# Row maxima in the scores' units, one slot ahead, with queries two head pairs ahead

## The chip, the cores and the metric

One Trainium2 chip, all 8 cores, each with one element of the batch; no core talks to another. The metric is the device time of the slowest core in microseconds, the median of several executions.

## What is computed

A gated cross-attention layer and a gated mixture-of-experts layer, in float32:

```python
# per batch element: x (256, 128), ctx (1601, 128); 16 heads of 64
q = layernorm(x) @ Wq + bq;  k = ctx @ Wk + bk;  v = ctx @ Wv + bv
probs = softmax(q / 8 @ k.T)                       # 256 x 1601 for each head
x = x + tanh(g_xattn) * ((probs @ v) @ Wo + bo)
y = layernorm(x)
logits = y @ Wr * routing_bias                     # 7 routed experts, the best 2 weighted by sigmoid
x = x + tanh(g_ffn) * (expert_shared(y) + sum(w_e * expert_e(y)))
# expert(y) = (silu(y @ Wg) * (y @ Wu)) @ Wd, hidden width 352
```

## The kernel before, in words

Every engine's queue is written out by hand, and semaphores order the engines. Queries, keys and scores are kept as two float32r parts, high and low; ScalarE makes the high part from a PSUM bank (`queries_hi`, `keys_hi`), VectorE then the low part (`queries_lo`, `keys_lo`), and three matmuls stand for one product.

Work goes by head pairs, j = 0 to 7. In each pair the 1601 keys (1602 with padding) fall into 7 units, u = 0 to 6, six of 256 keys and one of 65; one unit is one slot of the loop. In slot (j, u) TensorE issues S = `scores(j, u)`: for each head of the pair one bank, to which a matmul with a row of ones first brings minus the row maximum (`mrow`), then the three-part products with keys in the partitions. ScalarE takes the exponentials (L473) into a ring of four buffers, GpSimd adds them into `den` (L384 to L395; in the last pair VectorE does), and TensorE multiplies them by the values one slot later (`weighted_values`, L991). Once a pair, at u = 2, TensorE sums the denominators of the pair before (L1002) and projects its output (L1011), and VectorE adds it to `x1`.

The maximum has to be known before a pair's scores. So M = `maxima(j + 1, i)` computes high-part scores of the next pair with queries in the partitions, eight steps i, for four key chunks of about 402 columns (`CHUNKS`) and two tiles of queries; each step fills one bank for each head, and VectorE reduces each bank (`chunk_maximum`, L606). They are spread over slots 1 to 5 by `MAX_IN`. At u = 5 `row_maximum` joins them; at u = 6 TensorE transposes them (`transpose_maxima`, L952) and VectorE's `maximum_rows` (L618) writes `mrow`, for which S(j + 1, 0) waits. In its queue for u = 6 that comes after `expert_lo`.

In between lie the small jobs: queries of pair j + 1 and key chunks 0 and 1 in slot 0, chunks 2 and 3 in slots 1 and 2 (L880), the value groups of the next four heads in slots 3 to 6 (L880), and in pairs 2 to 5 the split of the expert weights: `expert_hi` on ScalarE (L485, L486) and `expert_lo` on VectorE (L653, L654), both in slots 3 and 5. SyncE loads expert weights once `sum_crow` (a bias row, in slot (1, 4)) is done.

PSUM has eight banks. S, M, the transposed context (`transpose_ctx`) and two prologue jobs take R's five in turn, small jobs W's two in turn, and the weighted values have the last. A job waits until the job that had its bank five (or two) turns ago has been read. `bank_order` lists the jobs as TensorE issues them, and `FIRST` is the part of that list for the prologue, which transposes the context, makes pair 0's queries, keys and maxima and the first values.

Of the kernel before, what the change touches and what calls it, by code (L numbers as in the profile page):

```python
# [11 lines left out]
P = 128  # L12
B, SQ, D = 8, 256, 128
SK = 1601
# [13 lines left out]
CHUNKS = [(0, 402, 402), (402, 402, 402), (804, 400, 400), (1204, SKE - 1204, SK - 1204)]  # L28
# [9 lines left out]
NMAX = NC * QT  # L38
# [12 lines left out]

MAX_IN = {1: (0,), 2: (1, 2), 3: (3, 4), 4: (5, 6), 5: (7,)}
EXPERT_IN = {(j, u): 2 * (j - 2) + (u == 5) for j in range(2, 6) for u in (3, 5)}


def value_group(j, u):

    if u < 3 or j // 2 + 1 >= H // QH:
        return None
    g = u - 3 if j % 2 == 0 else u + 1  # L60
    return (j // 2 + 1, g) if g < NV else None


def small_jobs(j, u):

    jobs = []
    if j + 1 < NP:
        if u == 0:
            jobs += [("q", j + 1), ("K", j + 1, 0), ("K", j + 1, 1)]
        if u in (1, 2):  # L70
            jobs.append(("K", j + 1, u + 1))
    if u == 2 and j:
        jobs += [("den", j - 1), ("o", j - 1)]
    if value_group(j, u):
        jobs.append(("V", *value_group(j, u)))
    if (j, u) == (1, 4):
        jobs.append("crow")
    if u == NU - 1 and j + 1 < NP:
        jobs.append(("mT", j + 1))
    return jobs  # L80


FIRST = ["xnT", "bias", ("ctx", 0), ("q", 0), ("K", 0, 0), ("ctx", 1), ("K", 0, 1), ("M", 0, 0), ("M", 0, 1), ("ctx", 2), ("K", 0, 2),
         ("M", 0, 2), ("M", 0, 3), ("ctx", 3), ("K", 0, 3), ("M", 0, 4), ("V", 0, 0), ("M", 0, 5), ("V", 0, 1), ("M", 0, 6), ("V", 0, 2),
         ("M", 0, 7), ("V", 0, 3), ("V", 0, 4), ("V", 0, 5), ("mT", 0), ("V", 0, 6)]

# [27 lines left out]
def build(nc, x, ctx, g_xattn, g_ffn, Wq, bq, Wk, bk, Wv, bv, Wo, bo,  # L114
# [48 lines left out]
    qT = sb("qT", [P, 2, 2, SQ], F32R, attn_only)  # L163
    cmax = sb("cmax", [P, 2, QT, 2, NC], F32, attn_only)
# [78 lines left out]
    def freed_by(key):  # L243
# [4 lines left out]
        if kind == "M":  # L248
            return max_done, 2 * (NMAX * key[1] + key[2]) + key[3] + 1
# [173 lines left out]
    def _(act):  # L423
# [69 lines left out]
        queries_hi(0)  # L493
        keys_hi(0, 0)
        for g in range(1, 4):
            context_hi(g)
            keys_hi(0, g)
        for g in range(NV):
            copy_values(0, g)

        for j in range(NP):
            for u in range(NU):
                exponentials(j, u)
                if u == 0 and j:
                    copy_o(j - 1)
# [49 lines left out]
    def _(dve):  # L555
# [46 lines left out]
        def chunk_maximum(j, i):  # L602
            c, qt = i // QT, i % QT
            for h in range(2):
                dve.wait_ge(row_done[h], ROW_AT[("M", j, i)] + 1)
                dve.tensor_reduce(cmax[:, j % 2, qt, h, c:c + 1], r_bank(("M", j, i, h))[:, 0:CHUNKS[c][2]], AX.X, ALU.max).then_inc(max_done, 1)  # L606

        def row_maximum(j):

            dve.wait_ge(max_done, 2 * NMAX * (j + 1))  # L610
# [79 lines left out]
        chunk_maximum(0, 2)  # L690
        chunk_maximum(0, 3)
        context_lo(3)
        keys_lo(0, 3)
        for i in range(4, NMAX):
            chunk_maximum(0, i)
        row_maximum(0)
        maximum_rows(0)

        for j in range(NP):
            for u in range(NU):  # L700
                if j == NP - 1 and u >= 2:
                    add_last_probabilities(u - 1)
                if j + 1 < NP:
                    for i in MAX_IN.get(u, ()):
                        chunk_maximum(j + 1, i)
                    if u == 5:
                        row_maximum(j + 1)
                    if u == 0:
                        queries_lo(j + 1)
                        keys_lo(j + 1, 0)  # L710
                        keys_lo(j + 1, 1)
                    if u in (1, 2):
                        keys_lo(j + 1, u + 1)
# [3 lines left out]
                if (j, u) == (1, 4):  # L717
# [3 lines left out]
                if u == NU - 1 and j + 1 < NP:  # L721
                    maximum_rows(j + 1)
# [151 lines left out]
    def _(pe):  # L874
# [61 lines left out]
        def maxima(j, i):  # L936

            c, qt = i // QT, i % QT
            at, n, _ = CHUNKS[c]
            banks = [r_for(("M", j, i, h)) for h in range(2)]  # L940
            pe.wait_ge(q_hi, j + 1)
            pe.wait_ge(k_hi, NC * j + c + 1)
            for h in range(2):
                rows = half_rows(h)
                pe.matmul(banks[h][:, 0:n], qT[rows, j % 2, 0, qt * P:(qt + 1) * P], kT[rows, j % 2, 0, at:at + n],  # L945
                          start=True, stop=True).then_inc(row_done[h], 1)
# [8 lines left out]
        def scores(j, u):  # L955
# [4 lines left out]
            if u == 0:  # L960
                pe.wait_ge(q_lo, j + 1)
                pe.wait_ge(k_lo, NC * (j + 1))
                pe.wait_ge(m_row, j + 1)
                pe.wait_ge(zeros, 3)
            for h in range(2):
                rows = half_rows(h)
                pe.matmul(banks[h][0:w, 0:m * SQ], ones_r[rows, 0:w], mrow[rows, j % 2, 0:m * SQ], start=True, stop=False, skip_group_check=True)  # L967
            for i in range(m):
                at = (t0 + i) * P
                for s, r in PASSES:  # L970
                    for h in range(2):
                        rows = half_rows(h)
                        last = pe.matmul(banks[h][0:w, i * SQ:(i + 1) * SQ], kT[rows, j % 2, s, at:at + w], qT[rows, j % 2, r, :],  # L973
# [74 lines left out]
        transpose_ctx(3)  # L1048
# [7 lines left out]
        maxima(0, 7)  # L1056
        values(0, 3)
        values(0, 4)
        values(0, 5)
        transpose_maxima(0)  # L1060
        values(0, 6)

        for j in range(NP):
            for u in range(NU):
                scores(j, u)
                if j + 1 < NP:
                    for i in MAX_IN.get(u, ()):
                        maxima(j + 1, i)
# [130 lines left out]
```

## Time and profile before

| | us |
|---|---|
| median of 3 runs | 315.44 (315.2 to 318.0) |
| the profiled execution | 314.54 |
| its span, slowest core (0) | 312.7 |
| spans of the eight cores | 309.1 to 312.7 |
| mean granted clock of TensorE, core 0 | 0.929 of full speed |
| TensorE, VectorE, ScalarE, GpSimd busy | 258.1, 171.0, 130.8, 126.9 |

The span runs from the first to the last instruction of a core. Busy time is the union of an engine's instructions; it doesn't tell which engine holds up the others. S(0, 0) begins at 34.99 us, S(7, 0) at 256.26; what follows is the last pair, and then the experts' layer.

### The profile page before, as it was taken

How to read it: one execution, taken by the hardware profiler on the slowest of the kernel's cores; microseconds unless marked ns; L12 is line 12 of the kernel's file. 1: busy time of each engine (PE TensorE's matmuls, PEld its weight loads, DVE VectorE, ACT ScalarE, POOL GpSimd, SP SyncE). 2: the span in 40 equal slices, each digit the busy share in tenths (PEclk: the TensorE clock that was granted, in tenths of full speed). 3: DMA queues.
4: the chain of work that ended last, by engine and by line, in shares of the span. 5: the costliest groups of instructions: out<-in, count | busy, mean ns of one | idle time of the engine just before them, and what ended most of it. 6: DMA issues, size and time to landing. Idle time of an engine off the chain costs nothing.

```text
span 312.7 us, 5376 instructions; the slowest of 8 cores (309.1 to 312.7 us)
## 1 busy us (share of the span) xinstructions
PE 258.1 (83%) x2003; PEld 190.3 (61%) x2003; DVE 171.0 (55%) x356; ACT 130.8 (42%) x258; POOL 126.9 (41%) x92
## 2 busy tenths in 40 slices
PE   5849898887988877987779877987689789989996
PEld 4626665665655655665446645665356557589995
DVE  2374356236526574356735584366725633746975
ACT  2312553463345244524434243524434224506673
POOL 5491065794673436054524436145516380000000
PEclk9956999999999999599968998799959999979999
DMA  5860000000050012100220022000000000000000
GB/s 141 222 98 2 0 3 0 1 2 1 2 138 2 0 48 59 33 2 0 71 70 2 1 63 66 12 2 0 0 2 0 2 0 3 0 2 1 2 2 17
DMA packets 11368, 8.39 MB, mean 27 GB/s; under 512 B 1534, under 2 KB 10960, under 8 KB 11344
## 3 DMA queue, kind: packets, MB, share of 16 engines
q1 hardware_dynamic: 11024, 7.92, 10.1%
q8 instruction: 17, 0.28, 0.4%
q10 hardware_dynamic: 320, 0.14, 0.2%
q14 instruction: 7, 0.06, 0.1%
HBM read 7.92 MB, written 0.13 MB: 26 GB/s over the span
## 4 chain that ended last, share of the span: by engine, by line
PE 64%; DVE 18%; ACT 8%; issue 4%; POOL 3%; DMA 1%; ACTq 0%; DVEq 0%
PE W L880 14%; PE PV L991 13%; PE R L973 11%; PE R L967 7%; PE R L1119 5%; PE R L945 4%; DVE cmax L606 4%; DVE w_spare L654 4%; PE W L1011 3%; POOL den L387 3%; DVE w_spare L653 3%; ACT probs L473 2%; PE PV L1022 2%; DVE kT L599 2%; ACT kT L453 2%
## 5 line engine op out<-in xcount | busy, mean ns | idle before, releaser
L387 POOL TENSOR_TENSOR den<-den,probs 128x1024 f32<-128x1024 f32 x28 | 66.4, 2370 | 64.2 <-ACT probs L473 64.0
L473 ACT ACTIVATE probs<-R 128x512 f32<-128x512 f32 (+1 forms) x112 | 57.2, 562 | 77.9 <-PE R L973 77.8
L606 DVE TENSOR_REDUCE cmax<-R 128x1 f32<-128x402 f32 (+2 forms) x128 | 66.7, 568 | 15.5 <-PE R L945 14.4
L991 PE MATMUL PV<-probs,vs 128*64 128x256 f32 (+1 forms) x416 | 58.9, 402 | 0.1
L973 PE MATMUL R<-qT,kT 64*128 64x256 f32 (+1 forms) x624 | 48.7, 288 | 0.0
L973 PEld LDWEIGHTS R<-qT,kT 64*128 64x128 f32 (+1 forms) x624 | 47.2, 193 | 2.0
L967 PE MATMUL R<-mrow,ones_r 64*128 64x512 f32 (+1 forms) x112 | 27.9, 492 | 18.6 <-DVE mrow L618 13.7
L384 POOL TENSOR_TENSOR den<-probs 128x1024 f32<-128x1024 f32 x7 | 16.7, 2382 | 56.0 <-ACT probs L473 56.0
L599 DVE SCALAR_TENSOR_TENSOR kT<-W,bcol,kT 128x402 fp32r<-128x402 f32 (+2 forms) x32 | 20.3, 634 | 34.7 <-ACT kT L453 34.6
L880 PE MATMUL W<-ctxT,wk_s 128*128 128x402 f32 (+2 forms) x96 | 31.0, 441 | 9.7 <-DVE ctxT L588 6.5
L945 PE MATMUL R<-kT,qT 64*128 64x402 f32 (+2 forms) x128 | 25.7, 397 | 14.5 <-DVE cmax L606 9.5
L991 PEld LDWEIGHTS PV<-probs,vs 128*64 128x64 f32 (+1 forms) x416 | 25.3, 138 | 17.6 <-issue 6.5
L453 ACT ACTIVATE kT<-W,bcol 128x402 fp32r<-128x402 f32 (+2 forms) x32 | 19.1, 597 | 36.8 <-PE W L880 36.8
L459 ACT ACTIVATE vs<-W 128x512 f32<-128x512 f32 (+1 forms) x28 | 15.9, 567 | 36.4 <-PE W L880 36.2
L880 PEld LDWEIGHTS W<-ctxT,wk_s 128*128 128x128 f32 x96 | 19.4, 234 | 19.1 <-issue 12.6
L967 PEld LDWEIGHTS R<-mrow,ones_r 64*128 64x128 f32 (+1 forms) x112 | 10.8, 184 | 31.6 <-issue 27.3
L880 PE MATMUL W<-wv_s,ctxT 128*128 128x256 f32 (+1 forms) x156 | 26.8, 309 | 0.5 <-ACT vs L459 0.5
L880 PEld LDWEIGHTS W<-wv_s,ctxT 128*128 128x128 f32 (+1 forms) x156 | 21.0, 195 | 10.0 <-issue 9.2
L945 PEld LDWEIGHTS R<-kT,qT 64*128 64x128 f32 x128 | 13.1, 193 | 21.3 <-issue 13.3
L593 DVE SCALAR_TENSOR_TENSOR qT<-W,bcol,qT 128x256 fp32r<-128x256 f32 x8 | 3.9, 484 | 28.4 <-ACT qT L448 28.4
L653 DVE TENSOR_TENSOR w_spare<-w_raw,w_spare 128x960 fp32r<-128x960 f32 x7 | 8.6, 1233 | 16.0 <-ACT w_spare L486 16.0
L1119 PE MATMUL R<-xnT,w_spare 128*128 128x256 f32 (+1 forms) x102 | 13.2, 279 | 0.0
(136 smaller groups left out, 293.0 us busy)
## 6 DMA issues: line engine op xcount, KB each, us to landing
w_raw<-in_L_ffn_routed_gate SPq DMA_DIRECT2D x7, 176.0 KB, 2.4
w_raw<-in_L_ffn_routed_up SPq DMA_DIRECT2D x7, 176.0 KB, 2.5
wo<-in_L_xattn_Wo SPq DMA_DIRECT2D x2, 512.0 KB, 9.8
w_raw<-in_L_ffn_routed_down SPq DMA_DIRECT2D x14, 64.0 KB, 2.3
ctx_raw<-in_ctx SPq DMA_DIRECT2D x3, 256.0 KB, 6.0
wq_raw<-in_L_xattn_Wq SPq DMA_DIRECT2D x1, 448.0 KB, 8.5
wk_raw<-in_L_xattn_Wk SPq DMA_DIRECT2D x1, 448.0 KB, 8.8
wv_raw<-in_L_xattn_Wv SPq DMA_DIRECT2D x1, 384.0 KB, 7.3
```

Source lines behind the costliest of these rows:

```text
L387: pool.tensor_tensor(den[:, j % 2], den[:, j % 2], probs[:, U % RING], ALU.add).then_inc(den_added, 1)
L453: act.activation(kT[:, j % 2, 0, at:at + n], w_bank(("K", j, c))[:, 0:n], ACT.Identity, bias=bcol[:, BK + j:BK + j + 1]).then_inc(k_hi, 1)
L473: act.activation(probs[0:n, U % RING, h, 0:m * SQ], r_bank(("S", j, u, h))[0:n, 0:m * SQ], ACT.Exp).then_inc(exp_done, 1)
L599: dve.scalar_tensor_tensor(kT[:, j % 2, 1, at:at + n], w_bank(("K", j, c))[:, 0:n], bcol[:, BK + j:BK + j + 1], kT[:, j % 2, 0, at:at + n] ...
L606: dve.tensor_reduce(cmax[:, j % 2, qt, h, c:c + 1], r_bank(("M", j, i, h))[:, 0:CHUNKS[c][2]], AX.X, ALU.max).then_inc(max_done, 1)
L653: dve.tensor_tensor(w[:, 1, full], w_raw[:, k, full], w[:, 0, full].bitcast(F32), ALU.subtract)
L880: last = pe.matmul(o, stationary(s), moving(m), start=start and i == 0, stop=stop and i == 2)
L945: pe.matmul(banks[h][:, 0:n], qT[rows, j % 2, 0, qt * P:(qt + 1) * P], kT[rows, j % 2, 0, at:at + n], start=True, stop=True).then_inc(row_ ...
L967: pe.matmul(banks[h][0:w, 0:m * SQ], ones_r[rows, 0:w], mrow[rows, j % 2, 0:m * SQ], start=True, stop=False, skip_group_check=True)
L973: last = pe.matmul(banks[h][0:w, i * SQ:(i + 1) * SQ], kT[rows, j % 2, s, at:at + w], qT[rows, j % 2, r, :], start=False, stop=(s, r) == P ...
L991: last = pe.matmul(PV[side * DH:(side + 1) * DH, h * SQ:(h + 1) * SQ], vs[0:w, q % 2, kt, a, :], probs[0:w, U % RING, h, i * SQ:(i + 1) * ...
L1119: last = pe.matmul(o[0:n, :], expert(e)[:, s, part * HID + at:part * HID + at + n], xnT[:, m, :], start=(i == 0), stop=(i == 2))
```

## The change

Key chunks become 512, 512, 512 and 66 columns. The maxima of the next pair are taken unit by unit as the scores are: `maxima(j, u)` puts both query tiles of one unit side by side into one bank for each head (four matmuls of 256 columns), and `unit_maximum` reduces a bank as two rows at once. In slot (j, u) the maxima of unit u + 1 of the next pair are taken, and in slot 6 those of unit 0 of the pair after that. For that the queries are made two pairs ahead (slot 4, a third buffer), and chunk 0 of the keys too (slot 5); chunks 1, 2 and 3 of the next pair's keys are in slots 0, 1 and 3. Scores wait for each key chunk's low part by itself, where they had waited for all four in slot 0.

In a slot TensorE now issues S, M, keys, denominators and projection, queries, transposed maxima, values, and the weighted values last. On VectorE `maximum_rows` leads slot 6. Value groups are in slots 1, 3, 4 and 6 of even pairs and 3, 4 and 6 of odd ones. `expert_hi` is in slots 2 and 5, `expert_lo` in 3 and 6; `sum_crow` moves to slot (1, 5). The prologue transposes the context parts earlier, takes pair 0's maxima by units, and makes pair 1's queries, its first key chunk and its first maxima.

```diff
-CHUNKS = [(0, 402, 402), (402, 402, 402), (804, 400, 400), (1204, SKE - 1204, SK - 1204)]
+CHUNKS = [(0, BANK), (BANK, BANK), (2 * BANK, BANK), (3 * BANK, SKE - 3 * BANK)]
...
-MAX_IN = {1: (0,), 2: (1, 2), 3: (3, 4), 4: (5, 6), 5: (7,)}
-EXPERT_IN = {(j, u): 2 * (j - 2) + (u == 5) for j in range(2, 6) for u in (3, 5)}
+EXPERT_IN = {(j, u): 2 * (j - 2) + (u == 5) for j in range(2, 6) for u in (2, 5)}
+EXPERT_LO_IN = {(j, u + 1): e for (j, u), e in EXPERT_IN.items()}
+VALUES_IN = ((1, 3, 4, 6), (3, 4, 6))
...
+def keys_in(j, u):
+    at = {0: (j + 1, 1), 1: (j + 1, 2), 3: (j + 1, 3), 5: (j + 2, 0)}.get(u)
+    return at if at and at[0] < NP else None
+def maxima_in(j, u):
+    at = (j + 1, u + 1) if u + 1 < NU else (j + 2, 0)
+    return at if at[0] < NP else None
...
+        def unit_maximum(j, u):
+            w = SK - UNITS[u][0] * P if u == NU - 1 else 2 * P
             for h in range(2):
-                dve.wait_ge(row_done[h], ROW_AT[("M", j, i)] + 1)
-                dve.tensor_reduce(cmax[:, j % 2, qt, h, c:c + 1], r_bank(("M", j, i, h))[:, 0:CHUNKS[c][2]], AX.X, ALU.max).then_inc(max_done, 1)
+                dve.wait_ge(row_done[h], ROW_AT[("M", j, u)] + 1)
+                dve.tensor_reduce(cmax[:, j % 2, :, h, u], r_bank(("M", j, u, h)).rearrange("p (t k) -> p t k", t=QT)[:, :, 0:w], AX.X,
+                                  ALU.max).then_inc(max_done, 1)
...
         context_lo(0)
         queries_lo(0)
+        context_lo(1)
         keys_lo(0, 0)
-        context_lo(1)
+        context_lo(2)
         keys_lo(0, 1)
-        chunk_maximum(0, 0)
-        chunk_maximum(0, 1)
-        context_lo(2)
+        context_lo(3)
+        unit_maximum(0, 0)
+        unit_maximum(0, 1)
         keys_lo(0, 2)
...
         row_maximum(0)
+        queries_lo(1)
+        keys_lo(1, 0)
         maximum_rows(0)
+        unit_maximum(1, 0)
...
+                if u == NU - 1 and j + 1 < NP:
+                    maximum_rows(j + 1)
+                if maxima_in(j, u):
+                    unit_maximum(*maxima_in(j, u))
+                if u == 5 and j + 1 < NP:
+                    row_maximum(j + 1)
+                if keys_in(j, u):
+                    keys_lo(*keys_in(j, u))
                 if u == 2 and j:
                     denominators(j - 1)
                     accumulate(j - 1)
+                if u == 4 and j + 2 < NP:
+                    queries_lo(j + 2)
...
-                if (j, u) in EXPERT_IN:
-                    expert_lo(EXPERT_IN[(j, u)])
-                if u == NU - 1 and j + 1 < NP:
-                    maximum_rows(j + 1)
+                if (j, u) in EXPERT_LO_IN:
+                    expert_lo(EXPERT_LO_IN[(j, u)])
...
+            for t in range(QT):
+                for h in range(2):
+                    rows = half_rows(h)
+                    last = pe.matmul(banks[h][:, t * SQ:t * SQ + n], qT[rows, j % 3, 0, t * P:(t + 1) * P], kT[rows, j % 2, 0, at:at + n],
+                                     start=True, stop=True)
...
                 scores(j, u)
+                if maxima_in(j, u):
+                    maxima(*maxima_in(j, u))
+                if keys_in(j, u):
+                    keys(*keys_in(j, u))
+                if u == 2 and j:
+                    sum_probabilities(j - 1)
+                    project(j - 1)
+                if u == 4 and j + 2 < NP:
+                    queries(j + 2)
+                if u == NU - 1 and j + 1 < NP:
+                    transpose_maxima(j + 1)
+                if value_group(j, u):
+                    values(*value_group(j, u))
...
                 if u:
                     weighted_values(j, u - 1)
                 elif j:
                     weighted_values(j - 1, NU - 1)
```

## Rows read from the trace of the kernel before

**Rows 1.** Windows, core 0: length, busy of each engine (instructions), clock, DMA share, GB/s.
```profile
0.00:34.00 34.00, 24.32 (x106) 18.30 (x106) 15.59 (x35) 10.16 (x20) 15.97 (x33) 0.80 0.46 106
...
90.60:125.00 34.40, 26.92 (x233) 19.32 (x235) 19.50 (x34) 14.62 (x28) 17.31 (x12) 1.00 0.11 28
125.00:160.00 35.00, 27.78 (x210) 19.15 (x212) 19.75 (x34) 14.13 (x27) 15.08 (x7) 0.89 0.13 36
```

**Rows 2.** Waits of TensorE, 90.6 to 125: in total, times, longest.
```profile
PE R L967 <- DVE mrow L618: 3.2, 2, 2.3
PE R L945 <- DVE cmax L606: 1.3, 2, 0.6
PE R L967 <- DVE cmax L606: 1.2, 1, 1.2
PE R L945 <- issue: 1.0, 1, 1.0
PE W L880 <- DVE qT L593: 0.9, 1, 0.9
PE W L1011 <- DVE kT L599: 0.6, 1, 0.6
```

**Rows 3.** Windows of one microsecond, core 0, columns as in rows 1.
```profile
126.00:127.00 1.00, 1.00 (x6) 1.00 (x5) 0.00 (x0) 0.75 (x2) 0.00 (x0) 0.50 0.24 66
```

**Rows 4.** Timeline, VectorE and then GpSimd: start, length, instruction.
```profile
112.35 2.45 DVE L654 TENSOR_TENSOR w_first<-w_raw,w_first 96x128 fp32r<-96x128 f32 x1
...
112.28 2.36 POOL L387 TENSOR_TENSOR den<-den,probs 128x1024 f32<-128x1024 f32 x1 [2.30 <-ACT probs L473]
```

**Rows 5.** Timeline of TensorE: start, length, instructions, [idle before].
```profile
34.99 0.50 PE L967 MATMUL R<-mrow,ones_r 64*128 64x512 f32 x2
...
58.01 0.33 PE L967 MATMUL R<-mrow,ones_r 64*65 64x256 f32 x2
...
58.62 1.08 PE L991 MATMUL PV<-probs,vs 128*64 128x256 f32 x8
...
60.46 0.38 PE L952 MATMUL W<-ident,nmax 128*128 128x128 f32 x2
61.82 0.50 PE L967 MATMUL R<-mrow,ones_r 64*128 64x512 f32 x2 [0.98 <-DVE mrow L618]
...
90.83 0.51 PE L967 MATMUL R<-mrow,ones_r 64*128 64x512 f32 x2 [0.98 <-DVE mrow L618]
...
98.45 0.51 PE L967 MATMUL R<-mrow,ones_r 64*128 64x512 f32 x2
...
99.49 0.34 PE L945 MATMUL R<-kT,qT 64*128 64x402 f32 x2
...
100.85 1.08 PE L991 MATMUL PV<-probs,vs 128*64 128x256 f32 x8
101.86 0.82 PE L880 MATMUL W<-ctxT,wk_s 128*128 128x398 f32 x3
102.52 0.95 PE L1002 MATMUL W<-ones,den 128*128 128x2 f32 x8
104.03 1.16 PE L1011 MATMUL W<-wo,o_sb 128*128 128x128 f32 x8 [0.56 <-DVE kT L599]
...
108.53 0.98 PE L880 MATMUL W<-wv_s,ctxT 128*128 128x256 f32 x6
...
123.78 0.50 PE L967 MATMUL R<-mrow,ones_r 64*128 64x512 f32 x2 [2.26 <-DVE mrow L618]
...
256.26 0.50 PE L967 MATMUL R<-mrow,ones_r 64*128 64x512 f32 x2 [0.98 <-DVE mrow L618]
```

**Rows 6.** The tile cmax: durations in ns, min/median/max, first and last start, shapes.
```profile
L606 DVE TENSOR_REDUCE cmax<-R x128: 551/567/579, 16.1 to 252.8; 128x1 f32<-128x402 f32 x64, 128x1 f32<-128x400 f32 x32, 128x1 f32<-128x397 f32 x32
```

**Rows 7.** Waits of TensorE, 0 to 34.
```profile
PE W L880 <- DVE ctxT L588: 6.5, 3, 2.7
```

**Rows 8.** Window in the experts' layer, core 0, columns as in rows 1.
```profile
283.00:308.00 25.00, 25.00 (x215) 24.81 (x214) 20.65 (x62) 17.48 (x41) 0.00 (x0) 1.00 0.01 2
```

More of the change, by code:

```diff
@@ L248, in freed_by @@
         if kind == "M":
-            return max_done, 2 * (NMAX * key[1] + key[2]) + key[3] + 1
+            return max_done, 2 * (NU * key[1] + key[2]) + key[3] + 1
         if kind == "ctx":
@@ L493, in _ @@
         queries_hi(0)
+        context_hi(1)
         keys_hi(0, 0)
[L495 to L498, printed above, removed]
+        context_hi(2)
+        keys_hi(0, 1)
+        context_hi(3)
+        keys_hi(0, 2)
+        keys_hi(0, 3)
+        for g in range(3):
+            copy_values(0, g)
+        queries_hi(1)
+        copy_values(0, 3)
+        keys_hi(1, 0)
+        for g in range(4, NV):
             copy_values(0, g)
@@ L503, in _ @@
                 exponentials(j, u)
+                if keys_in(j, u):
+                    keys_hi(*keys_in(j, u))
+                if u == 4 and j + 2 < NP:
+                    queries_hi(j + 2)
+                if value_group(j, u):
+                    copy_values(*value_group(j, u))
                 if u == 0 and j:
@@ L702, in _ @@
                     add_last_probabilities(u - 1)
[L703 to L713, printed above, removed]
+                if u == NU - 1 and j + 1 < NP:
[4 more added lines that the diff above has]
+                    row_maximum(j + 1)
+                if keys_in(j, u):
+                    keys_lo(*keys_in(j, u))
                 if u == 2 and j:
@@ L934, in values, with maxima @@
             last.then_inc(v_ps, 1)
[L936 to L940, printed above, removed]
+        def maxima(j, u):
+            t0, m = UNITS[u]
+            at, n = t0 * P, SKE - t0 * P if u == NU - 1 else 2 * P
+            banks = [r_for(("M", j, u, h)) for h in range(2)]
             pe.wait_ge(q_hi, j + 1)
[L942 to L946, printed above, removed]
+            pe.wait_ge(k_hi, NC * j + u // 2 + 1)
+            for t in range(QT):
[3 more added lines that the diff above has]
+                                     start=True, stop=True)
+                    if t == QT - 1:
+                        last.then_inc(row_done[h], 1)
         def transpose_maxima(j):
@@ L972, in scores @@
                         rows = half_rows(h)
-                        last = pe.matmul(banks[h][0:w, i * SQ:(i + 1) * SQ], kT[rows, j % 2, s, at:at + w], qT[rows, j % 2, r, :],
+                        last = pe.matmul(banks[h][0:w, i * SQ:(i + 1) * SQ], kT[rows, j % 2, s, at:at + w], qT[rows, j % 3, r, :],
                                          start=False, stop=(s, r) == PASSES[-1], skip_group_check=True)
@@ L1055, in _ @@
         values(0, 2)
-        maxima(0, 7)
+        queries(1)
         values(0, 3)
+        keys(1, 0)
         values(0, 4)
+        transpose_maxima(0)
         values(0, 5)
-        transpose_maxima(0)
+        maxima(1, 0)
         values(0, 6)
```

104 lines of the change are left out of this document (38 added, 66 removed).

## The prediction

> **What bounds the kernel now.** I read the stages first. The steady pairs last 34 to 35 us, and of the engines TensorE is the busiest, but with 27 to 28 us only; in the later of the two stages its granted clock is 0.89 as well [rows 1]. So TensorE's queue is the thing to follow. Then what TensorE waited for in such a pair: 3.2 us for VectorE's `mrow`, 2.5 for its `cmax` reductions, 0.9 for the low part of `qT`, 0.6 for that of `kT`, and 1.0 "issue" at a maxima matmul; 8.2 us in all, 1.0 of it the wait that ends the pair before [rows 2]. The dear one is the `mrow` wait at the pair's end, 2.26 us before 123.78 [rows 5]. A little later the clock stands at 0.50, the 1.2 GHz level [rows 3], for about 7 us, so the wait costs some 3 us beyond itself. Pairs 0, 1 and 6 end in waits of 1.0 and show no drop. So the loop is bound by TensorE's work and by what VectorE's queue order makes it wait.
>
> Why `mrow` is late: at u = 6 VectorE has `expert_lo` ahead of `maximum_rows`, and its small second instruction stands behind GpSimd's addition into `den`: the row of slot 4 shows 2.45 us for 128 columns, ending 0.15 us after that addition [rows 4].
>
> **TensorE's work in one pair**, as distances between starts [rows 5]. Full unit of scores 98.45 to 99.49 = 1.04, short one 58.01 to 58.62 = 0.61: 6 x 1.04 + 0.61 = 6.85. Weighted values 100.85 to 101.86 = 1.01, short one about 0.6: 6.65. A key chunk 0.66 (101.86 to 102.52) to 0.82, four of them 2.9. A value group 0.98 less an overlap of 0.07: 0.92, 3 or 4 a pair, 3.2. Queries half of that (three matmuls of 256 columns for six), 0.46. Denominators 0.9, projection 1.1. Transposed maxima 0.3.
>
> **The change, part by part.**
> *Maxima.* Removed: 8 steps of two 402-column matmuls (0.34 each, 0.27 with the overlap), 2.2 us. Added: 6 units of four 256-column matmuls, the scores' own shape, 12 of which take 0.69 of a unit's 1.04: 0.23 each; and a short one, at most half of the eight 2-column matmuls that take 0.95, between 0.1 and 0.48. Sum 1.5. On VectorE 16 reductions of 402 columns (median 567 ns [rows 6]) become 12 of 512 elements and 2 of 130. The two-row shape is not in the trace. From below 0.53 each (no dearer than now, less the overlap), from above 0.72 (567 x 512/402); I take 0.65, nearer the upper end, as the elements are 1.27 times as many. Sum about 8.3, as now.
> *Keys and values.* Chunks of 512, 512, 512 and 66 have the same columns, and value groups only change slots: 0.
> *Rings of banks.* A slot now takes two row banks for S, then two for M. M's second bank needs the first reduction of the slot before; S needs only reductions two slots back. A plain slot lasts 1.04 + 0.23 + 0.95 + 1.01 = 3.2 us; M is ready at 1.4, reduced at 2.7, and that bank is wanted at 4.3 (its first half is free at 2.1). So the `cmax` and "issue" waits (3.5 us) go.
> *Queries two pairs ahead.* K(j+1,1) no longer stands behind `queries_lo` in the two-bank ring: 0.9 goes. `keys_lo(.,2)` now ends a slot before the projection: 0.6 goes. What `queries_lo` holds up next is K(j+2,0) in slot 5.
> *End of a pair.* `maximum_rows` leads VectorE's slot 6, and TensorE has V (0.92) and weighted values (1.01) behind the transposes. From the transposes to the next S takes 61.82 - 60.46 = 1.36, now covered by 0.3 + 1.9. Without V, in pair 6, 1.3 lies there and up to 0.3 is waited. What is late next: M(j+2,0) is reduced after `mrow`, then comes `expert_lo`; the next reduction then ends just before its bank is wanted.
> *Expert parts.* The high part goes a slot earlier (from 3 to 2), the low part a slot behind its high part (3 and 6). In slot 3 it starts beside an addition into `den`. If both its instructions wait for one (2.4 us each, and a microsecond of work between, about 6), M(j+1,5)'s reduction and `queries_lo` come late and hold TensorE 1.0 and 0.9 us in slot 5; if none waits, 0. The row shows the second one waiting, so I take 1.2. The expert weights' transfers, released by `sum_crow` a slot later, still have three slots before ScalarE wants them; hidden.
> *Prologue.* TensorE waits 6.5 us for low parts of `ctxT` [rows 7], queued on VectorE behind reductions; now they come ahead of the first maxima. But q(1), K(1,0) and M(1,0) come in, 0.46 + 0.95 + 0.23 = 1.6. S(0,0) begins at 34.99 now. Ends: 34.99 + 1.6 - 6.5 = 30.1 if every wait goes, 36.6 if none does. TensorE will still wait there for banks that reductions free; I take 32.0, with 4.6 of the 6.5 gone.
>
> **The sum.** Pair 2 lasts 123.78 - 90.83 = 32.95 us [rows 5]; its pieces, with maxima at 2.2 and four V, come to 25.0 and its own waits to 7.2. Of the 0.7 left over for hand-overs I keep 0.5 in each pair.
> - Pair 0 (no denominators, six weighted values, four V): 6.85 + 6.06 + 2.9 + 0.46 + 3.7 + 0.3 + 1.5 + 0.5 = 22.3.
> - Pair 1 (three V, the bias row 0.2): 6.85 + 6.65 + 2.9 + 0.46 + 2.76 + 2.0 + 0.3 + 1.5 + 0.2 + 0.5 = 24.1.
> - Pairs 2 to 5: 6.85 + 6.65 + 2.9 + 0.46 + 3.2 + 2.0 + 0.3 + 1.5 + 0.5 = 24.4, with the stall 25.6; four are 102.4.
> - Pair 6 (three key chunks, no V, no queries): 6.85 + 6.65 + 2.0 + 2.0 + 0.3 + 1.3 + 0.5 + 0.3 = 19.9.
>
> That is 168.7 from S(0,0) to S(7,0), against 256.26 - 34.99 = 221.3 now. Pair 7 and the experts' layer stay: 312.7 - 256.26 = 56.4. Span 32.0 + 168.7 + 56.4 = 257.1. The profiled execution took 314.54 us with a span of 312.7, so 1.84 lies around it: 258.9. It was 0.9 under the median of 315.44, so I forecast **260 us**.
>
> **Rivals.**
> *A. A new stall brings the low clock back once in each of pairs 2 to 5.* For it: an idle stretch of 2.3 us did so. Against: those of 1.0 did not. It costs 4 x (0.7 more waiting + 3.3) = 16: 276 us. Chance 0.12.
> *B. VectorE becomes the bound of the expert pairs.* It is busy 19.5 us in the stage of pair 2 [rows 1], 76% of 25.6, and waits in order in each slot for `keys_hi` or M. At one more microsecond lost in half of the slots a pair is 28 us: 4 x 2.4 = 10, so 270 us. Against: slots 0, 1 and 4 to 6 have room. Chance 0.12.
> *C. A lower clock for dense work on all cores.* Every TensorE is now 97% busy for 170 us. Against: from 283 to 308 us it is busy 25.00 of 25 us at a granted 1.00 [rows 8], and the other cores 23.0 to 25.0, also at 1.00. Were four fifths granted in the loop, its 160 us of work would take 40 more: 300 us. Chance 0.05. The Trainium skill ("TensorE: Matmul & The Clock Gate", Seeing it yourself) says that once three cores of a die run dense matmuls, a current limit takes the die to 13/16 of the clock; by that rule 160 us become 197 and the forecast 297. The dense stretch of this trace does not agree with it.
> *D. The other side: in every slot M(s) waits for a reduction.* If reductions of M and the work queued among them outlast a slot, TensorE idles in each, and the clock falls to 1.2 GHz for long stretches, as it did over the prologue (0.80 on average [rows 1]). There work takes up to twice as long. The loop's gain is 53 us, so it decides once a third of its 160 us of work runs at that level; all of it would give 420 us. The 1.6 us in hand in each slot speak against it. Chance 0.02.
> *E. The small terms miss:* no stall in slot 3 (-4.8), a prologue that gains nothing (+3). 254 to 266 us, inside the forecast.
>
> **The numbers.** Forecast with E 0.69, A 0.12, B 0.12, C 0.05, D 0.02. Low end: no stall and a prologue of 30.1 give 253. The high end takes in B and A and stops short of C: 280. One per cent is about what a measurement of this kernel tells from no change. Faster by over 1%: nearly all but D, 0.97; within 1%: 0.01; slower: 0.02.
>
> **What would show it.** Right: S(j+1,0) follows the weighted values with no `mrow` wait over 0.3 us; granted clock 1.00 from the prologue's end through pair 6; no TensorE wait for `cmax` but in slot 5 of pairs 2 to 5; pairs of 22, 24, 25 to 26 and 20 us; S(0,0) at 32. Wrong: a clock under 1 in the loop (A, C), VectorE over 90% busy with TensorE waiting in most slots (B), reductions over 720 ns, S(0,0) after 35 us.

## The result and the profile after

| | before | after |
|---|---|---|
| median, us | 315.88 | 253.32 (252.41 to 254.12) |
| ratio of the times | | 0.801, 95% interval 0.796 to 0.806 |
| profiled execution and its span | 314.54, 312.7 | 253.4, 251.6 |
| S(0, 0) and S(7, 0) begin | 34.99, 256.26 | 32.46, 195.11 |
| S(7, 0) to the end of the span | 56.4 | 56.5 |

Some 62 us went. The forecast was 260, with 253 at its low end; the ratio times the 315.44 us that the forecast started from is 252.6, just below that end. Some executions run slower on one die at a lower granted clock; the ratios leave them out, the medians don't. The page of the changed kernel (busy time and share; then the granted clock in 40 slices):

```profile
PE 240.0 (95%) x2099; PEld 185.3 (74%) x2099; DVE 174.4 (69%) x340; ACT 129.1 (51%) x258; POOL 128.8 (51%) x92
...
PEclk9995999999999999999999999999999999799999
```

TensorE is at 95% where it was at 83%, and of the dips of its clock (stretches at a granted 0.50) one is left in the prologue and one in front of the experts' layer. The stages, columns as in [rows 1], then TensorE's timeline, and its prologue waits for `cmax` and for the low part of `ctxT` (6.5 us in [rows 7]):

```profile
0.00:32.46 32.46, 26.01 (x132) 20.86 (x133) 17.43 (x37) 11.38 (x22) 16.05 (x33) 0.89 0.51 111
...
78.44:103.06 24.62, 24.62 (x230) 18.38 (x231) 18.31 (x32) 14.66 (x28) 14.88 (x11) 1.00 0.19 46
103.06:126.69 23.63, 23.63 (x224) 17.18 (x222) 19.64 (x33) 13.83 (x27) 15.05 (x8) 1.00 0.18 46
```

```profile
32.46 0.50 PE L987 MATMUL R<-mrow,ones_r 64*128 64x512 f32 x2
...
54.43 0.50 PE L987 MATMUL R<-mrow,ones_r 64*128 64x512 f32 x2
...
78.44 0.51 PE L987 MATMUL R<-mrow,ones_r 64*128 64x512 f32 x2 [0.21 <-issue]
...
97.98 0.31 PE L963 MATMUL R<-kT,qT 64*128 64x66 f32 x4
98.22 0.97 PE L897 MATMUL W<-ctxT,wk_s 128*128 128x512 f32 x3
...
100.97 0.44 PE L972 MATMUL W<-ident,nmax 128*128 128x128 f32 x2
...
102.04 1.08 PE L1011 MATMUL PV<-probs,vs 128*64 128x256 f32 x8
103.06 0.50 PE L987 MATMUL R<-mrow,ones_r 64*128 64x512 f32 x2
...
195.11 0.50 PE L987 MATMUL R<-mrow,ones_r 64*128 64x512 f32 x2 [0.16 <-issue]
```

```profile
PE R L963 <- DVE cmax L622: 1.6, 2, 0.9
...
PE R L963 <- DVE ctxT L604: 0.6, 1, 0.6
```

These are the rows of core 4, the slowest; over the eight cores S(0, 0) begins between 31.1 and 33.1 us. Pairs 0 to 6 last 21.97, 24.01, 24.62, 23.63, 24.62, 23.62 and 20.18 us. In pairs 2 and 3, as in nearly all, TensorE is busy for the whole length; there is no wait for `mrow` at S(3, 0) (2.26 in [rows 5]), and the clock is at 1.00, the 2.4 GHz level, in every stage of the loop. The loop has become TensorE's work and almost nothing else: of the waits of TensorE between S(0, 0) and S(7, 0) of the kernel before, 39.6 us in all, 0.4 us is left.

```profile
PE R L967 <- DVE mrow L618: 13.7, 7, 3.1
PE R L945 <- DVE cmax L606: 9.5, 15, 0.6
PE R L945 <- issue: 5.1, 6, 1.0
PE R L967 <- DVE cmax L606: 5.0, 4, 1.2
PE W L1011 <- DVE kT L599: 3.4, 6, 0.6
PE W L880 <- DVE qT L593: 2.9, 3, 1.0
```

The pieces that the forecast took from [rows 5] held: 23.9 of work for a pair of 2 to 5, 24.1 measured with the hand-overs in it.

VectorE, and then GpSimd, in slots 2 to 4 of pair 2, and the group of the long two-row reductions (busy, mean ns | idle before):

```profile
88.14 1.98 DVE L644 TENSOR_SCALAR rden<-drec,tg 128x4 f32<-128x4 f32 x1
...
92.64 2.86 DVE L670 TENSOR_TENSOR w_first<-w_raw,w_first 128x960 fp32r<-128x960 f32 x1
95.42 0.28 DVE L671 TENSOR_TENSOR w_first<-w_raw,w_first 96x128 fp32r<-96x128 f32 x1
95.63 1.27 DVE L622 TENSOR_REDUCE cmax<-R 128x2 f32<-128x512 f32 x2
96.82 0.47 DVE L609 SCALAR_TENSOR_TENSOR qT<-W,bcol,qT 128x256 fp32r<-128x256 f32 x1
```

```profile
87.74 2.36 POOL L398 TENSOR_TENSOR den<-den,probs 128x1024 f32<-128x1024 f32 x1 [1.60 <-ACT probs L484]
92.10 2.39 POOL L398 TENSOR_TENSOR den<-den,probs 128x1024 f32<-128x1024 f32 x1 [2.00 <-ACT probs L484]
95.79 2.38 POOL L398 TENSOR_TENSOR den<-den,probs 128x1024 f32<-128x1024 f32 x1 [1.30 <-ACT probs L484]
```

```profile
L622 DVE TENSOR_REDUCE cmax<-R 128x2 f32<-128x512 f32 x96 | 61.4, 683 | 18.8 <-PE R L963 18.7
```

The two-row reduction takes 683 ns, and two of them 1.27, so they start 0.6 apart: the forecast said 0.65. VectorE's small `rden` now takes 1.98 us and ends with GpSimd's addition (90.10); `expert_lo`'s first instruction, at 92.64, ends at 95.50, 1.0 us after the addition of 92.10 does, and the second one goes through in 0.28, before GpSimd's next addition begins at 95.79. The reduction of M(3, 5) starts at 95.63 and `queries_lo` ends at 97.29; TensorE asks for what they free at 97.98 and 98.22. Nothing waits.

### The profile page after: what moved, and what is told of

It reads as the page before. It is cut to its first block, busy times and chain, and to the rows that moved or that the text cites. A ratio compares the mean times of both kernels' runs of the same rounds, so it can differ in the third digit from the quotient of the medians.

```text
span 251.6 us, 5536 instructions; the slowest of 8 cores (249.2 to 251.6 us)
## 1 busy us (share of the span) xinstructions
PE 240.0 (95%) x2099; PEld 185.3 (74%) x2099; DVE 174.4 (69%) x340; ACT 129.1 (51%) x258; POOL 128.8 (51%) x92
## 3 DMA queue, kind: packets, MB, share of 16 engines
q1 hardware_dynamic: 11024, 7.92, 13.3%
## 4 chain that ended last, share of the span: by engine, by line
PE 91%; DVE 5%; ACT 1%; DMA 1%; issue 1%; POOL 0%; DVEq 0%; ACTq 0%
PE PV L1011 20%; PE W L897 19%; PE R L993 14%; PE R L987 9%; PE R L1137 6%; PE R L963 5%; PE W L1031 3%; PE W L1022 3%; PE PV L1042 2%; PE PV L1169 2%; PE W L1169 1%; PE W L972 1%; DMA x<-in_x 1%; DVE cmax L622 1%; PE W L1137 1%; DVE kT L615 1%
## 5 line engine op out<-in xcount | busy, mean ns | idle before, releaser
L622 DVE TENSOR_REDUCE cmax<-R 128x2 f32<-128x512 f32 (+1 forms) x112 | 65.4, 627 | 28.3 <-PE R L963 28.3
L398 POOL TENSOR_TENSOR den<-den,probs 128x1024 f32<-128x1024 f32 x28 | 66.6, 2377 | 33.2 <-ACT probs L484 32.3
L993 PEld LDWEIGHTS R<-qT,kT 64*128 64x128 f32 (+1 forms) x624 | 43.7, 181 | 2.0
L897 PE MATMUL W<-ctxT,wk_s 128*128 128x512 f32 (+1 forms) x96 | 27.9, 400 | 0.0
L615 DVE SCALAR_TENSOR_TENSOR kT<-W,bcol,kT 128x512 fp32r<-128x512 f32 (+1 forms) x32 | 20.2, 630 | 10.7 <-ACT kT L464 10.7
L963 PE MATMUL R<-kT,qT 64*128 64x256 f32 (+1 forms) x224 | 23.2, 285 | 2.2 <-DVE cmax L622 1.6
L470 ACT ACTIVATE vs<-W 128x512 f32<-128x512 f32 (+1 forms) x28 | 15.8, 566 | 12.2 <-PE W L897 11.9
L464 ACT ACTIVATE kT<-W,bcol 128x512 fp32r<-128x512 f32 (+1 forms) x32 | 19.1, 596 | 4.7 <-PE W L897 4.6
L963 PEld LDWEIGHTS R<-kT,qT 64*128 64x128 f32 x224 | 17.9, 191 | 3.8 <-DVE cmax L622 2.1
L897 PEld LDWEIGHTS W<-ctxT,wk_s 128*128 128x128 f32 x96 | 15.3, 193 | 4.6
L1137 PE MATMUL R<-xnT,w_spare 128*128 128x256 f32 (+1 forms) x102 | 13.2, 279 | 0.0
L670 DVE TENSOR_TENSOR w_spare<-w_raw,w_spare 128x960 fp32r<-128x960 f32 x7 | 13.1, 1874 | 0.0
L406 POOL TENSOR_TENSOR den<-den 128x512 f32<-128x512 f32 x7 | 12.8, 1831 | 0.5
```

What stands on the lines that cost most here:

```text
L398: pool.tensor_tensor(den[:, j % 2], den[:, j % 2], probs[:, U % RING], ALU.add).then_inc(den_added, 1)
L464: act.activation(kT[:, j % 2, 0, at:at + n], w_bank(("K", j, c))[:, 0:n], ACT.Identity, bias=bcol[:, BK + j:BK + j + 1]).then_inc(k_hi, 1)
L615: dve.scalar_tensor_tensor(kT[:, j % 2, 1, at:at + n], w_bank(("K", j, c))[:, 0:n], bcol[:, BK + j:BK + j + 1], kT[:, j % 2, 0, at:at + n] ...
L622: dve.tensor_reduce(cmax[:, j % 2, :, h, u], r_bank(("M", j, u, h)).rearrange("p (t k) -> p t k", t=QT)[:, :, 0:w], AX.X, ALU.max).then_in ...
L897: last = pe.matmul(o, stationary(s), moving(m), start=start and i == 0, stop=stop and i == 2)
L963: last = pe.matmul(banks[h][:, t * SQ:t * SQ + n], qT[rows, j % 3, 0, t * P:(t + 1) * P], kT[rows, j % 2, 0, at:at + n], start=True, stop= ...
```

## Experiments

All times are medians; the kernel before measured 316.8, 316.4 and 317.1 us beside the three groups of runs, and the changed kernel, run again beside the last group, 255.66 with a ratio of 0.802 (0.798 to 0.806). In the differences below, the ratio of an altered form of the changed kernel is set against 0.8015, halfway between that kernel's two ratios, and that of an altered form of the kernel before against 1; the difference is multiplied by 316.8.

**1. `maximum_rows` ahead of the second expert part, in the kernel before.**

```diff
-                if (j, u) in EXPERT_IN:
+                if (j, u) in EXPERT_IN and u != 5:
                     expert_lo(EXPERT_IN[(j, u)])
                 if u == NU - 1 and j + 1 < NP:
                     maximum_rows(j + 1)
+                if u == NU - 1 and (j, 5) in EXPERT_IN:
+                    expert_lo(EXPERT_IN[(j, 5)])
```

> The kernel before with one move on VectorE: in pairs 2 to 5 the low part of slot 5's expert weights stands behind maximum_rows in slot 6, not ahead of it. Theory (the end-of-pair wait is VectorE's queue order, and the wait brings the clock down): the four waits for mrow fall from 2.3 to 3.1 us to the 1.0 us that pairs 0, 1 and 6 show, and the stretches at a granted 0.50 behind them go; 4 x (1.7 + 3.3) = 20 us, so about 296 us. Rival (the low clock comes from something else in these pairs): only the waits go, 4 x 1.7 = 7, so about 309 us. Rival (mrow is late for another reason): 316 us.

301.16 us, ratio 0.950 (0.947 to 0.953): 15.8 us less. Its waits for `mrow` and `qT` (in total, times, longest) and a window over pairs 2 to 6:

```profile
PE R L969 <- DVE mrow L618: 6.9, 7, 1.0
...
PE W L882 <- DVE qT L593: 6.6, 7, 1.0
...
116.00:256.00 140.00, 115.43 (x1004) 80.54 (x1001) 86.51 (x153) 61.90 (x120) 67.82 (x32) 1.00 0.09 24
```

The waits fell from 13.7 to 6.9 us, as expected, and the granted clock over 116 to 256 us is 1.00 where the kernel before had 0.90. 15.8 - 6.8 leaves 9.0 for four vanished dips, 2.25 net for each, not 3.3. But the wait for `qT`, 0.9 us in a pair, comes back in four pairs (2.9 us before, 6.6 here): behind a dip TensorE was late itself and did not wait there. With these 3.7 us the four dips cost 12.7 us of work, 3.2 each. The kernel before shows both prices by itself: pair 3 lasts 34.6 us on six cores and 32.6 on cores 5 and 6, where no dip follows the same wait of 2.3 us, and where there is the wait of 0.9. The cause is shown; what was missed in the expectation is that a dip hides a wait.

Why `mrow` is late at u = 6 of pair 2, in the kernel before (VectorE's timeline):

```profile
120.50 1.16 DVE L653 TENSOR_TENSOR w_spare<-w_raw,w_spare 128x960 fp32r<-128x960 f32 x1 [2.37 <-ACT w_spare L486]
121.58 1.35 DVE L654 TENSOR_TENSOR w_spare<-w_raw,w_spare 96x128 fp32r<-96x128 f32 x1
122.86 0.68 DVE L618 CAST mrow<-W 128x512 fp32r<-128x512 f32 x1
```

`expert_lo` is the last job of slot 5 in VectorE's queue. It starts late, as VectorE waits 2.37 us for ScalarE's `expert_hi`; its second instruction then takes 1.35 us, where that of slot 4 in [rows 4] took 2.45.

**2. The reverse, in the changed kernel:** `expert_lo` of slot 6 ahead of `maximum_rows`.

```diff
+                if u == NU - 1 and (j, u) in EXPERT_LO_IN:
+                    expert_lo(EXPERT_LO_IN[(j, u)])
                 if u == NU - 1 and j + 1 < NP:
                     maximum_rows(j + 1)
...
-                if (j, u) in EXPERT_LO_IN:
+                if u != NU - 1 and (j, u) in EXPERT_LO_IN:
                     expert_lo(EXPERT_LO_IN[(j, u)])
```

> The changed kernel with the low part of an expert's weights ahead of maximum_rows in slot 6 of pairs 2 to 5, as it was before. Theory: mrow comes some 2 us later than now (it ends at 102.1, TensorE asks for it at 103.06), so TensorE waits about 1.3 us at each of four pair ends and the clock stays up: 253 + 5 = 258 us. Rival (any end-of-pair wait brings the clock down): 253 + 4 x 4.6 = 271 us. Rival (the order is of no account once values and weighted values cover the wait): 253 us.

267.25 us, ratio 0.843 (0.841 to 0.846), 13.2 us more. TensorE's waits at the four pair ends, and the clock from pair 2 on:

```profile
PE R L989 <- DVE mrow L635: 8.4, 4, 2.3
...
78.00:200.00 122.00, 113.57 (x1000) 83.07 (x998) 91.71 (x140) 62.30 (x119) 67.32 (x35) 0.94 0.13 33
```

The waits are 1.9 to 2.3 us, 8.4 in all, not 1.3 each, and the clock does fall, though not behind every one. On core 1, the slowest, pairs 3, 4 and 6 have a granted clock of 0.88, 0.94 and 0.92 and last 3.0, 1.5 and 1.5 us longer by it: with the waits 14.4 us, all that the loop grew by on this core. Behind the wait of 1.9 us that ends pair 2 there is a dip on three of the eight cores, behind the one that ends pair 4 on none. Longer than expected: `expert_lo`'s two instructions take 1.78 and 1.35 us there (100.92 to 103.97), beside GpSimd's additions, where 1.16 and 0.28 are their times alone. That the order makes `mrow` late held; the size of the waits and "the clock stays up" did not, and the result lies between the theory and the rival of 271.

**3 and 4. Extra work on VectorE in slot 3 of pairs 2 to 5,** two and four reductions. (A tile for their results, and a wait for `wo` ahead of the loop, are added too.)

```diff
+                if u == 3 and 2 <= j <= 5:
+                    for i in range(2):      # four in the second kernel
+                        dve.tensor_reduce(extra[:, 4 * (NU * j + u) + i:4 * (NU * j + u) + i + 1], wo2[:, 0:8, :].rearrange("p h d -> p (h d)"), AX.X, ALU.max)
```

> The changed kernel with two reductions of 1024 columns from SBUF more on VectorE (about 1.1 us each) behind the expert's low part in slot 3 of pairs 2 to 5; their results are used nowhere. Theory (slot 3 has about 1 us in hand, which is why the stall of 1.2 us that was forecast did not come): queries_lo ends 2.3 us later, at 99.6 instead of 97.3, against 98.2 at which TensorE asks for its bank; a stall of about 1.4 us in four pairs, 259 us. Rival (VectorE's delays are covered by the ring of banks whatever they are): 253 us. Rival (there is no slack, the forecast stall was absent because VectorE's work was shorter than thought): the full 4 x 2.3 = 9, 262 us.

> As the run with two extra reductions, but with four, about 4.5 us on VectorE in slot 3 of pairs 2 to 5. Theory: beyond the slack every microsecond counts, so 2.3 us a pair more than with two: 259 + 9 = 268 us, and with idle stretches of TensorE of 2 us or more the granted clock falls behind some of them, up to 4 x 3.3 more: 268 to 281 us. Rival (all covered): 253 us.

258.93 us, ratio 0.816 (0.813 to 0.819), 4.6 more; and 276.7 us, ratio 0.873 (0.871 to 0.875), 22.7 more. TensorE's waits in slot 5 of pair 2, with two and then with four, and two windows of three microseconds from the latter:

```profile
99.62 0.41 PE L968 MATMUL R<-kT,qT 64*128 64x66 f32 x4 [0.49 <-issue]
100.56 0.96 PE L902 MATMUL W<-ctxT,wk_s 128*128 128x512 f32 x3 [0.53 <-DVE qT L610]
```

```profile
99.77 0.63 PE L968 MATMUL R<-kT,qT 64*128 64x66 f32 x4 [2.75 <-issue]
100.71 1.65 PE L902 MATMUL W<-ctxT,wk_s 128*128 128x512 f32 x3 [0.31 <-DVE qT L610]
```

```profile
97.00:100.00 3.00, 0.25 (x5) 0.26 (x4) 3.00 (x4) 1.08 (x2) 1.73 (x2) 0.87 0.33 58
100.00:103.00 3.00, 2.69 (x11) 1.62 (x13) 1.30 (x6) 0.60 (x2) 0.64 (x1) 0.50 0.00 0
```

Two reductions take 2.25 us and bring 1.02 of waiting in each of four pairs, and these pairs last 1.3 to 1.4 us longer; so slot 3 has about 1 us in hand (0.9 to 1.2). Four bring 3.06 in a pair, 12.2 in all, and the clock falls after each: 22.7 - 12.2 = 10.5, or 2.6 a dip; on core 7, whose rows these are, the last dip is the shorter (a clock of 0.94 over its pair, 0.89 over the others). Waits of 0.49 and 0.53 us left the clock alone, one of 2.75 did not. So VectorE's stalls in slot 3 are real beyond the slack, as both theories had it, and the changed kernel stays below it.

**5 and 6. The maxima by units alone,** in the kernel before, at their old places (`MAX_IN = {1: (0,), 2: (1, 2), 3: (3,), 4: (4, 5), 5: (6,)}`, chunks of 512, `maxima` and `unit_maximum` of the changed kernel with a `qT` of two buffers); and the same with the edit of experiment 1.

> The kernel before with the maxima taken by the scores' units (seven steps of four 256-column matmuls, key chunks of 512, one reduction of two rows of 256 for each bank) and nothing else moved: they stay in slots 1 to 5 and expert_lo stays ahead of maximum_rows. Theory (the tiling itself gives 0.7 us of TensorE a pair, and one of the three waits for a second step in a slot goes): 7 x 1.3 = 9 us less, about 307 us. Rival (the tiling is what makes the loop free of waits): 290 us or less. Rival (no gain, TensorE's time only turns into waiting): 316 us.

> The kernel before with the maxima by units and with maximum_rows ahead of the second expert part, the two edits together. Theory (they add up): 301 - 9 = 292 us; the 39 us from there to the changed kernel then come from what is moved one slot and one pair ahead and from the prologue. Rival (the units only pay once the order is right): 280 us or less.

311.4 us, ratio 0.981 (0.975 to 0.986), 6 less; and 296.7 us, ratio 0.937 (0.934 to 0.941), 20 less. The two add up, within the intervals. The units' TensorE waits, in the first of the two:

```profile
PE R L971 <- DVE mrow L619: 13.3, 7, 2.9
PE R L947 <- issue: 9.4, 14, 0.9
```

The tiling leaves the end-of-pair waits where they were (13.3 us of 13.7) and 9.4 us at the maxima, where there were 14.6. With 7 times 0.7 less work that would make 10 us; 6 came. Pair by pair, where both kernels have the same dips, it is 0.9 to 1.5 us less, 9 in all; against that stand more dips (one in pair 1 on cores 1 and 4, behind waits of 1.0, 0.8 and 0.6 us) and a later S(0, 0), 34.3 to 38.5 us over the eight cores for 33.5 to 35.6. The other 43 us, from 296.7 to the changed kernel, are from what is moved. Experiments 7, 8 and 9 undo three of these moves one by one; the rest (queries two pairs ahead, the slots of keys and maxima) was not taken apart.

**7. Unit 0 of the next pair's maxima in slot 0,** not a slot and a pair early.

```diff
-    at = (j + 1, u + 1) if u + 1 < NU else (j + 2, 0)
-    return at if at[0] < NP else None
+    return [] if j + 1 >= NP or u + 1 == NU else [(j + 1, 0), (j + 1, 1)] if u == 0 else [(j + 1, u + 1)]
...
```

> The changed kernel with the maxima of unit 0 of the next pair taken in slot 0 beside those of unit 1, not one slot ahead in slot 6 of the pair before. Theory: slot 0 then takes six row banks, and the last waits for the exponential of the same slot's scores, about 0.5 us in seven pairs; 253 + 3.5 = 257 us. Rival (what VectorE has to do in slots 6 and 0 is what the early unit protects: two units' reductions behind an expert's low part hold up slot 1): 253 + 3.5 + 4 x 2 = 265 us. Rival (no matter): 253 us.

260.34 us, ratio 0.823 (0.820 to 0.826), 6.7 more. Its first wait is the one expected:

```profile
PE R L960 <- ACT probs L482: 3.4, 6, 0.6
```

3.4 us in six waits. The other 3 us have no wait that names them and stay open; they are spread evenly, as each of the seven pairs lasts 0.8 to 1.1 us longer. A rival of 12 us for VectorE's queue is out.

**8. The weighted values right behind the maxima in the slot.**

```diff
                 if maxima_in(j, u):
                     maxima(*maxima_in(j, u))
+                if u:
+                    weighted_values(j, u - 1)
+                elif j:
+                    weighted_values(j - 1, NU - 1)
...
-                if u:
-                    weighted_values(j, u - 1)
-                elif j:
-                    weighted_values(j - 1, NU - 1)
```

> The changed kernel with the weighted values right behind the maxima in TensorE's slot, as they were before, and keys, values and transposed maxima last. Theory (the weighted values at the end cover the way from the transposed maxima to the next scores): with only V behind the transposes 0.4 us of 1.36 is uncovered, and keys come 1 us later in their slot, so M(j+2,0) waits some 0.3; about 0.7 us in seven pairs, 258 us. Rival (the order in the slot is free): 253 us. Rival (keys' low parts pile up on VectorE): over 262 us.

261.65 us, ratio 0.828 (0.825 to 0.831), 8.4 more, where the theory had about 5 and the last rival over 9:

```profile
PE R L987 <- DVE mrow L635: 5.0, 7, 1.2
...
PE R L963 <- ACT kT L464: 1.3, 5, 0.3
```

Seven waits for `mrow`, 5.0 us, and five for the early keys, 1.3; the other 2 us have no wait that names them. The place of the weighted values is what covers the end of a pair, and it is worth more than was reckoned: 0.7 us a pair, not 0.4.

**9. The prologue in the old order:** each `context_lo(g)`, `context_hi(g)` and `transpose_ctx(g)` behind the keys, and on VectorE the reductions, of the chunk ahead of it.

```diff
-        context_lo(1)
         keys_lo(0, 0)
-        context_lo(2)
+        context_lo(1)
         keys_lo(0, 1)
-        context_lo(3)
         unit_maximum(0, 0)
         unit_maximum(0, 1)
+        context_lo(2)
         keys_lo(0, 2)
         unit_maximum(0, 2)
         unit_maximum(0, 3)
+        context_lo(3)
         keys_lo(0, 3)
...
```

> The changed kernel with the prologue's context parts, first keys and first maxima in the order of before (each context part behind the reductions of the chunk ahead of it); the early queries, keys and maxima of pair 1 stay. Theory: the waits for low parts of ctxT (6.5 us before, 0.6 now) come back, S(0,0) begins near 36 us instead of 32.5, and the loop and the rest stay: 257 us. Rival (the prologue is bound by the reductions, in whatever order): 253 us.

262.95 us, ratio 0.828 (0.824 to 0.831), 8.2 more. The wait for `ctxT`, S(0, 0), and the clock over 40 slices:

```profile
PE W L897 <- DVE ctxT L604: 7.2, 3, 2.9
...
39.22 0.51 PE L987 MATMUL R<-mrow,ones_r 64*128 64x512 f32 x2
...
PEclk9976589999999999999999999999999999998888
```

The waits come back as 7.2 us, and S(0, 0) begins at 39.2, 3 us later than expected: two to three slices of the prologue run at the low clock. Over the eight cores it begins between 37.4 and 39.2 us, median 38.0, where the changed kernel has 29.8 to 33.5 in its two traces, medians 32.3 and 31.7. So the old order costs 6 to 7 us there, and all eight cores lie above the 36.6 that the prediction took as its upper end. The last four slices, at 8, are the third level of the clock that the last section tells of; the changed kernel had it too when it was run beside this one.

**10. GpSimd's additions cut short.** The denominators come out wrong.

```diff
-                pool.tensor_tensor(den[:, j % 2], den[:, j % 2], probs[:, U % RING], ALU.add).then_inc(den_added, 1)
+                pool.tensor_tensor(den[:, j % 2, :, 0:8], den[:, j % 2, :, 0:8], probs[:, U % RING, :, 0:8], ALU.add).then_inc(den_added, 1)
```

> The changed kernel with GpSimd's additions into den from u = 2 on cut to 8 of 512 columns for each head; the denominators are therefore wrong, and that is the part left out. Theory (VectorE's instructions on SBUF wait for GpSimd's additions: rden took 1.98 us against 0.23 before, the expert's first low instruction 2.86 against 1.16 in slot 3): rden falls to 0.23 us and the low parts to 1.16 and 0.28, and the time stays at 253 us, as TensorE waits for none of them. Rival (the waits for GpSimd cost something that TensorE's waits don't show, or ScalarE's waits for GpSimd do): 250 us. Rival (rden is slow for another reason): rden still near 2 us.

254.22 us, ratio 0.801 (0.798 to 0.804), the same. The tile `rden` (durations in ns, min/median/max):

```profile
L644 DVE TENSOR_SCALAR rden<-drec,tg x8: 229/230/1606, 64.4 to 214.5; 128x4 f32<-128x4 f32 x8
```

The median of `rden` falls from 1974 to 230 ns, and the low part in slot 3 takes 1149 and 282. So VectorE's long instructions were waits for GpSimd, and next to nothing of this kernel's time hangs on them: pairs 1 to 5 last 0.1 us less each. In slot 6 the first low instruction still takes 2.0 us, beside the two additions that were kept.

**11. Idle transposes in the prologue's waits.**

```diff
         maxima(0, 0)
+        keep_warm(2)
         maxima(0, 1)
         keys(0, 2)
         maxima(0, 2)
+        keep_warm(3)
         maxima(0, 3)
         keys(0, 3)
+        keep_warm(3)
         maxima(0, 4)
```

> The changed kernel with eight idle transposes into an unused bank at the three places of the prologue where TensorE waits for reductions (2, 3 and 3 of them). Theory (the granted clock falls to 0.50 at 19.7 us because of those waits, and the 7 us at that level hold up the values and maxima behind): the clock stays at 1.00 and S(0,0) begins 1 to 2 us earlier, at about 31: 251.5 us. Rival (VectorE's reductions set the end of the prologue): S(0,0) stays at 32.4 and the time at 253 us.

251.99 us, ratio 0.793 (0.790 to 0.797), against 0.802 (0.798 to 0.806) for the changed kernel beside it: 2.8 us less by the ratios, 1.3 less than the 253.32 us of the first measurement, and the fastest version. S(0, 0), and the stretch in which the changed kernel had 0.50 (from 20 to 26 us on core 4):

```profile
29.23 0.50 PE L987 MATMUL R<-mrow,ones_r 64*128 64x512 f32 x2
...
20.00:29.00 9.00, 7.80 (x56) 6.20 (x55) 5.97 (x15) 4.64 (x8) 2.82 (x2) 1.00 0.01 2
```

Eight transposes of no use bring S(0, 0) from 32.3 to 29.2 on the slowest cores of the two runs; over the eight cores it begins between 27.2 and 30.0. The expected clock and start both came. VectorE's reductions alone do not set the prologue's end.

## Why the prediction was wrong

The direction, the mechanism and the place of the gain were right: end-of-pair waits, their clock drops, the `cmax` and `qT` waits all went. The forecast's span was 257.1, the measured one 251.6, and the terms say where the 5.5 us lie.

- **The step that failed is the stall in slot 3 of pairs 2 to 5.** "The row shows the second one waiting, so I take 1.2." Four pairs were summed to 102.4 us and measured 96.5. The stall is 0. One of `expert_lo`'s two instructions did wait for GpSimd, the first (2.86 us for 1.15), but the second went through in 0.28, so the two took 3.1 us where alone they take 1.4 (experiment 10). The forecast put one wait at more than half the stall of two, 1.2 of 1.9 us, as if each microsecond of delay counted; but behind them lies about 1 us in hand (experiment 3), which has to be used up first. That is 4.8 of the 5.9.
- **The short value group.** The seventh has 65 keys and takes 0.52 (76.63 to 77.15 in pair 1), not the 0.92 that was counted for it in pairs 3 and 5: 0.8 of the rest. The hand-overs, 0.5 forecast, came out at 0.3 to 0.6. Pairs 0, 1 and 6 came to 66.2 for 66.3.
- **The clock.** "The wait costs some 3 us beyond itself": as lost work this held, 3.2 a dip in experiment 1, 3.0 for a whole one in experiment 2, and 1.5 for a shorter one. In the kernel before 0.9 of it was hidden, so that a dip there cost 2.0 to 2.25 net. The forecast's sum did not use this figure.
- **The prologue.** 32.0 forecast, 32.46 measured. That it came so close is partly luck: the two ends between which 32.0 was chosen missed that the clock falls with the waits. The old order gives 37.4 to 39.2 (experiment 9), not 36.6, so the reordering is worth 6 to 7 us and not 4.6.
- **The reductions, the keys, the pairs' other pieces, pair 6 and the tail** held: 0.65 us a reduction, 19.9 against 20.18, 56.4 against 56.5.
- **The low end.** 253 was reached by taking the stall out and 2 us off the prologue. That left nothing for the other terms' own errors, here the short value group and the rest, 1.1 us. With that much allowed below 253, the failed stall alone would not have put the time outside the range.
- **Why `mrow` is late.** The prediction laid it on `expert_lo` and its second instruction behind GpSimd. The first is right (experiment 1); of the second there is 1.1 us at the end of pair 2, and the longer part is that `expert_lo` stood 2.37 us waiting for ScalarE.
- **Rivals.** A, B and D did not occur; experiment 4 shows A's mechanism once VectorE has 4.5 us more to do. C did not occur in the loop: all eight cores had 1.00 there with TensorE busy for 162.3 to 162.4 of 162.65 us. It did occur elsewhere, see below.

## What to carry to other kernels

Where one engine's queue is written by hand, look at what stands ahead of the instruction that the busiest engine waits for, and give each producer a slot of lead before making anything shorter: here the smaller work, taken alone, was worth 6 us and the order, prologue included, some 56. In these runs a wait of TensorE of 2.3 us or more in the loop mostly brought a dip of the clock that cost another 1.5 to 3 us of work; waits of 1.9 us did so at times, and several waits below 1 us close together did in the prologue, where eight idle transposes were a cheap guard. A stall behind a delay is the delay less the slack: when one is priced by "it waited before", measure the slack too. And when a wait goes, look which wait it had been hiding.

## What was not expected of the hardware

A third level of the clock. In the changed kernel, run again, core 7 was granted 0.81 from about 228 us to its end, while core 4 had 1.00 in its experts' layer. Cores 2, 3 and 6 were as core 7, cores 0, 1 and 5 as core 4. Windows of core 7 and then of core 4:

```profile
202.00:205.00 3.00, 3.00 (x30) 1.84 (x30) 2.26 (x5) 0.76 (x2) 0.00 (x0) 1.00 0.00 0
...
229.00:232.00 3.00, 3.00 (x25) 3.00 (x24) 3.00 (x13) 1.84 (x5) 0.00 (x0) 0.81 0.00 0
```

```profile
216.00:246.00 30.00, 28.37 (x238) 27.69 (x238) 23.66 (x72) 18.95 (x44) 0.00 (x0) 1.00 0.01 1
```

In the changed kernel's loop, whose commonest matmuls have tiles of 64*128 or 128*64 and not 128*128, all eight cores had 1.00, though TensorE was as busy. The tiles can't be the whole reason: in the first trace of the changed kernel all eight cores had 1.00 from 222 to 248 us, in the experts' layer, with TensorE busy for 24.2 to 26.0 of 26 us. The Trainium skill ("TensorE: Matmul & The Clock Gate", Seeing it yourself) has a limit that takes a whole die to 13/16 of the clock, which is 0.81, once three of its cores run dense matmuls. By that rule it would have held in the loop too, and for all four cores of a die; these traces agree in neither, with 1.00 in the loop and two cores of each die at 0.81 behind it. The level goes with the cores' times: from S(7, 0) to the end the four cores at 0.81 took 58.3 to 59.0 us, the other four 55.6 to 56.3. It is in the traces of the four kernels run last (the changed kernel again and experiments 9, 10 and 11), on two or four neighbouring cores, and in none of the other ten. What decides which cores get it was not tried.

The other is that so small an instruction as `rden` (4 columns) stands for 1.98 us behind GpSimd's addition, where it took 0.23 before. The Trainium skill ("SBUF — State Buffer", Who interferes with whom) has the two engines share a port pair that one of them holds for a whole instruction; experiment 10 agrees with it.
